# An LSTM step in which f, g and i each have a PSUM bank of their own

**Profiler page.** The page is one execution under the profiler, slowest core; times in us unless marked ns, Lnnn a source line. Parts: engine busy times, 40 slices in busy tenths (PEclk is TensorE's granted clock), DMA queues, the critical chain, the costliest instruction groups (busy, mean ns, idle before and its releaser), DMA issues.

```text
span 2131.5 us, 119953 instructions
## 1 busy us (share of the span) xinstructions
PE 1984.3 (93%) x46044; PEld 1885.9 (88%) x46044; DVE 1413.0 (66%) x9683; ACT 616.8 (29%) x4099; POOL 5.5 (0%) x8
## 2 busy tenths in 40 slices
PE   7999999999999999999999999999999999999997
PEld 7889898898898988989889889898898988988986
DVE  5666666666666666666666666666666666666666
ACT  2222222222222222222222222222222222222222
POOL 1000000000000000000000000000000000000000
DMA  2000000000000000000000000000000000000000
GB/s 81 0 0 0 0 0 0 0 0 0 0 0 0 0 0 0 0 0 0 0 20 0 0 0 0 0 0 0 0 0 10 0 0 0 0 0 0 0 9 4
DMA packets 1719, 6.63 MB, mean 3 GB/s; under 512 B 416, under 2 KB 672, under 8 KB 1568
## 3 DMA queue, kind: packets, MB, share of 16 engines
q1 hardware_dynamic: 1696, 6.30, 0.8%
HBM read 4.20 MB, written 2.10 MB: 3 GB/s over the span
## 4 chain that ended last, share of the span: by engine, by line
PE 84%; DVE 8%; issue 5%; ACT 2%; DVEq 0%; POOLq 0%; DMA 0%; SPq 0%; POOL 0%
PE xw_ps L241 21%; PE o_ps L235 13%; PE f_ps L219 11%; PE gi_ps L227 10%; PE gi_ps L219 10%; PE o_ps L211 6%; PE f_ps L227 6%; PE f_ps L200 4%; DVE c_ps L445 1%; DVE scan_in L438 1%; ACT tanh_c_ps L326 1%; DVE xw_whole L381 1%; PE f_ps L197 1%; DVE h_parts L457 1%; PE gi_ps L197 1%
## 5 line engine op out<-in xcount | busy, mean ns | idle before, releaser
L241 PE MATMUL xw_ps<-x_sb,wx_sb 128*128 (+1 forms) x2016 | 619.6, 403 | 97.1 <-DVE xw_whole L381 90.2
L241 PEld LDWEIGHTS xw_ps<-x_sb,wx_sb 128*128 128x128 f32 x2016 | 521.8, 321 | 103.5 <-issue 95.3
L316 ACT ACTIVATE tanh_f<-f_sum_ps 128x4 f32<-128x4 f32 x1024 | 177.3, 173 | 1230.9 <-DVE f_sum_ps L426 1230.9
L426 DVE TENSOR_REDUCE f_sum_ps<-f_ps 128x4 f32<-128x8 f32 x1024 | 179.0, 175 | 280.8 <-PE f_ps L227 262.0
L227 PE MATMUL gi_ps<-h_parts,w_hi 128*128 128x8 f16 x8184 | 361.3, 167 | 0.0
L219 PE MATMUL gi_ps<-h_parts,w_lo 128*128 128x4 f16 x8184 | 360.3, 166 | 0.0
L235 PE MATMUL o_ps<-h_parts,w_hi 128*128 128x2 f16 x8184 | 360.3, 166 | 0.0
L219 PE MATMUL f_ps<-h_parts,w_lo 128*128 128x2 f16 x4092 | 270.6, 170 | 41.4 <-DVE h_parts L457 10.6
L211 PE MATMUL o_ps<-xw_sb,ident 128*128 (+1 forms) x3072 | 296.5, 173 | 2.4
L219 PEld LDWEIGHTS gi_ps<-h_parts,w_lo 128*128 128x128 f16 x8184 | 297.4, 104 | 0.0
L227 PEld LDWEIGHTS gi_ps<-h_parts,w_hi 128*128 128x128 f16 x8184 | 297.4, 104 | 0.0
(11 more groups left out here) (57 smaller groups left out, 2670.4 us busy)
## 6 DMA issues: line engine op xcount, KB each, us to landing
x_sb<-x_p SPq DMA_DIRECT2D x1, 1984.0 KB, 11.1
wx_sb<-w_x SPq DMA_DIRECT2D x1, 1024.0 KB, 5.0
wh_sb<-w_h SPq DMA_DIRECT2D x1, 1024.0 KB, 6.8
out_p<-out_sb SPq DMA_DIRECT2D x1, 1020.0 KB, 4.0
out_p<-out_sb SPq DMA_DIRECT2D x1, 512.0 KB, 2.7
out_p<-out_sb SPq DMA_DIRECT2D x1, 448.0 KB, 2.5
out_p<-out_sb SPq DMA_DIRECT2D x1, 68.0 KB, 1.6
x_sb<-x_p SPq DMA_DIRECT2D x1, 64.0 KB, 4.7
```

The lines of the kernel that those rows point to most:

```text
L241: return pe.matmul(xw_ps[:, chunk * n * B:(chunk + 1) * n * B], w_tile(wx_sb, m, g, k), x_sb[:, ts, k, :], start=(k == 0), stop=(k == KD - 1))
L316: act.activation(tanh_f[:], f_sum, ACT.Tanh, scale=unscale_reg).then_inc(tanh_f_done, 1)
L426: dve.tensor_reduce(f_sum.rearrange("p (m b) -> p m b", b=B), f_ps[:, :, 0].rearrange("p m s b -> p m b s"), AX.X, ALU.add).then_inc(f_sum ...
```

**Starting point.**

| | before |
|---|---|
| median of three runs | 2131.4 us |
| the profiled execution's own time | 2133.41 us |
| its span in the profile | 2131.5 us |
| granted TensorE clock | 1.00 |
| TensorE busy (matmuls) | 1984.3 us, 93% |
| VectorE busy | 1413.0 us, 66% |
| ScalarE busy | 616.8 us, 29% |
| plain step, from one first weight load of f (1001.38 us) to the next (1003.33 us) | 1.95 us |
| idle time of TensorE before the input product, put down to VectorE's read of the input sums | 90.2 us |
| that read, of all 8 chunks at once | 484 ns |

**Computes.**

```python
def step(carry, xw_t):                  # xw_t = x_t @ Wx + b, for all t
    prev_h, prev_c = carry
    a = xw_t + prev_h @ Wh              # [2, 1024]: gates i, f, o, g
    i = sigmoid(a[:, :Hdim]); f = sigmoid(a[:, Hdim:2 * Hdim])
    o = sigmoid(a[:, 2 * Hdim:3 * Hdim]); g = tanh(a[:, 3 * Hdim:])
    next_c = f * prev_c + i * g
    next_h = o * tanh(next_c)
    return (next_h, next_c), next_h
out = x + hs                            # hs: next_h of every step
```

**Modification.** g and i leave their common bank. f and g each have a bank with both parts of h side by side, added up on VectorE as before, the sum of g now into SBUF; i has a bank laid out as o's, its three products go into the same columns, and ScalarE takes its tanh from that bank directly. The tanh of g writes two slots of the scan's input through a broadcast read, and the tanh of i the slot between them; the second copy of g's input sums is gone, and with it the fifth cut. In a step the order on TensorE is: low weights of f and g and high weights of i with the high part of h, then, behind the wait for the low part, f, g, the other two products of i, and o. The input sums are read out of PSUM in two halves, in the last two steps of the group in which they were made, instead of in the first step of the next. Declarations of banks and semaphores, and the prologue's use of them, are cut from the diff.

```diff
         f_bank = bank("f_ps")
-        gi_bank = bank("gi_ps")
+        g_bank = bank("g_ps")
+        i_bank = bank("i_ps")
         o_bank = bank("o_ps")
         f_sum_bank = bank("f_sum_ps")
-        gi_sum_bank = bank("gi_sum_ps")
         c_bank = bank("c_ps")
         tanh_c_bank = bank("tanh_c_ps")
         xw_ps = bank("xw_ps")
-        f_ps = f_bank[:, 0:M * 2 * B].rearrange("p (m j s b) -> p m j s b", m=M, j=1, s=2)
-        gi_ps = gi_bank[:, 0:M * 3 * 2 * B].rearrange("p (m j s b) -> p m j s b", m=M, j=3, s=2)
-        o_ps = o_bank[:, 0:M * B].rearrange("p (m j b) -> p m j b", m=M, j=1)
+        f_ps, g_ps = (a[:, 0:M * 2 * B].rearrange("p (m j s b) -> p m j s b", m=M, j=1, s=2) for a in (f_bank, g_bank))
+        i_ps, o_ps = (a[:, 0:M * B].rearrange("p (m j b) -> p m j b", m=M, j=1) for a in (i_bank, o_bank))
         f_sum = f_sum_bank[:, 0:N]
-        gi_sum = gi_sum_bank[:, 0:N * 3].rearrange("p (m j b) -> p m j b", m=M, j=3)
...
-        def gate_ps(m, g):
-
-            if g == F:
-                return f_ps[:, m]
-            if g == I:
-                return gi_ps[:, m, 1:2]
-            return gi_ps[:, m, 0:3:2]
-
         @block.tensor
         def _(pe):
-            def put_parts(ps, slots, r, u, start):
-
-                of = xw_sb[:, r, :, slots, u]
+            def put_two(ps, g, r, u, start):
+
+                of = xw_sb[:, r, :, g:g + 1, u]
                 pe.matmul(ps.rearrange("p m j s b -> p m j (s b)"), ident[:],
                           of[:, :, :, 0:2].rearrange("p m j s b -> p m j (s b)"),
                           start=start, stop=False, skip_group_check=True)
                 return pe.matmul(ps[:, :, :, 0], ident[:], of[:, :, :, 2], start=False, stop=not start,
                                  skip_group_check=True)
-            def put_f(r, u, start):
-                return put_parts(f_ps, slice(F, F + 1), r, u, start)
-
-            def put_gi(r, u, start):
-                return put_parts(gi_ps, slice(G, G_AGAIN + 1), r, u, start)
-
-            def put_o(r, u, start):
+            def put_one(ps, g, r, u, start):
                 for part in range(X_PARTS):
-                    mm = pe.matmul(o_ps, ident[:], xw_sb[:, r, :, O:O + 1, u, part], start=(start and part == 0),
+                    mm = pe.matmul(ps, ident[:], xw_sb[:, r, :, g:g + 1, u, part], start=(start and part == 0),
                                    stop=(not start and part == X_PARTS - 1), skip_group_check=True)
                 return mm
-            def low_weights(g):
+            def low_weights(ps, g):
                 for k in range(M):
                     for m in range(M):
-                        out = gate_ps(m, g)[:, :, 0]
-                        pe.matmul(out, w_tile(w_lo, m, g, k), h_parts[:, k, 0:1].to_broadcast(out.shape),
+                        pe.matmul(ps[:, m, 0, 0], w_tile(w_lo, m, g, k), h_parts[:, k, 0],
                                   start=False, stop=False, skip_group_check=True)
-            def high_weights(g):
+            def both_parts(ps, g):
                 for k in range(M):
                     for m in range(M):
-                        out = gate_ps(m, g).rearrange("p j s b -> p j (s b)")
-                        both = h_parts[:, k].rearrange("p s b -> p (s b)")
-                        mm = pe.matmul(out, w_tile(w_hi, m, g, k), both.unsqueeze(1).to_broadcast(out.shape),
+                        mm = pe.matmul(ps[:, m, 0].rearrange("p s b -> p (s b)"), w_tile(w_hi, m, g, k),
+                                       h_parts[:, k].rearrange("p s b -> p (s b)"),
                                        start=False, stop=(k == M - 1), skip_group_check=True)
                 return mm
-            def o_weights():
-                for w, part in ((w_lo, 0), (w_hi, 0), (w_hi, 1)):
-                    for k in range(M):
-                        for m in range(M):
-                            mm = pe.matmul(o_ps[:, m, 0], w_tile(w, m, O, k), h_parts[:, k, part],
-                                           start=False, stop=(part == 1 and k == M - 1), skip_group_check=True)
+            def one_part(ps, w, g, part, stop=False):
+                for k in range(M):
+                    for m in range(M):
+                        mm = pe.matmul(ps[:, m, 0], w_tile(w, m, g, k), h_parts[:, k, part],
+                                       start=False, stop=(stop and k == M - 1), skip_group_check=True)
                 return mm
...
                 pe.wait_ge(f_sum_done, t + 1)
-                put_f(r_next, u_next, True)
+                put_two(f_ps, F, r_next, u_next, True)
                 if inputs:
                     if u == 0:
-                        pe.wait_ge(xw_whole_done, r + AHEAD)
+                        pe.wait_ge(xw_whole_done, M * (r + AHEAD))
                     mm = input_product(u // KD, u % KD, bass.ds((r + AHEAD) * U + LAG, U), U)
-                    if u == U - 1:
+                    if u >= U - M:
                         mm.then_inc(xw_done, 1)
-                pe.wait_ge(gi_sum_done, t + 1)
-                put_gi(r_next, u_next, True)
+                pe.wait_ge(g_sum_done, t + 1)
+                put_two(g_ps, G, r_next, u_next, True)
+                pe.wait_ge(tanh_i_done, t + 1)
+                put_one(i_ps, I, r_next, u_next, True)
                 pe.wait_ge(tanh_o_done, t + 1)
-                put_o(r_next, u_next, True)
+                put_one(o_ps, O, r_next, u_next, True)
                 pe.wait_ge(h_hi_done, t + 1)
-                low_weights(F)
-                low_weights(G)
-                low_weights(I)
+                low_weights(f_ps, F)
+                low_weights(g_ps, G)
+                one_part(i_ps, w_hi, I, 0)
                 pe.wait_ge(h_lo_done, t + 1)
-                high_weights(F).then_inc(f_done, 1)
-                high_weights(G)
-                high_weights(I).then_inc(gi_done, 1)
-                o_weights().then_inc(o_done, 1)
+                both_parts(f_ps, F).then_inc(f_done, 1)
+                both_parts(g_ps, G).then_inc(g_done, 1)
+                one_part(i_ps, w_hi, I, 1)
+                one_part(i_ps, w_lo, I, 0, True).then_inc(i_done, 1)
+                one_part(o_ps, w_hi, O, 0)
+                one_part(o_ps, w_lo, O, 0)
+                one_part(o_ps, w_hi, O, 1, True).then_inc(o_done, 1)
...
             def gate_tanhs(t):
                 act.wait_ge(f_sum_done, t + 1)
                 act.activation(tanh_f[:], f_sum, ACT.Tanh, scale=unscale_reg).then_inc(tanh_f_done, 1)
-                act.wait_ge(gi_sum_done, t + 1)
-                act.activation(scan_gig.rearrange("p (m b) e -> p m b e", b=B),
-                               gi_sum.rearrange("p m j b -> p m b j"), ACT.Tanh, scale=unscale_reg)\
-                   .then_inc(tanh_gi_done, 1)
+                act.wait_ge(g_sum_done, t + 1)
+                act.activation(scan_g, g_sum[:].unsqueeze(2).to_broadcast(scan_g.shape), ACT.Tanh, scale=unscale_reg)\
+                   .then_inc(tanh_g_done, 1)
+                act.wait_ge(i_done, t + 1)
+                act.activation(scan_i, i_ps.rearrange("p m j b -> p (m j b)"), ACT.Tanh, scale=unscale_reg)\
+                   .then_inc(tanh_i_done, 1)
...
-            def input_whole(ps):
-                dve.scalar_tensor_tensor(out=xw_whole[:].rearrange("p c u b -> p c (u b)"), in0=ps,
+            def input_whole(ps, m):
+                half = slice(m * 4, m * 4 + 4)
+                dve.scalar_tensor_tensor(out=xw_whole[:, half].rearrange("p c u b -> p c (u b)"), in0=ps[:, half],
                                          scalar=scale_a[:, 0:1],
-                                         in1=bias_sb[:].unsqueeze(2).to_broadcast([P, C, UB]),
+                                         in1=bias_sb[:, half].unsqueeze(2).to_broadcast([P, 4, UB]),
                                          op0=ALU.mult, op1=ALU.add).then_inc(xw_whole_done, 1)
...
             def cut_part2(r):
                 dve.wait_ge(xw_part1_done, r + 1)
-                dve.tensor_tensor(input_part(r, 2), left, input_part(r, 1), ALU.subtract).then_inc(xw_part2_done, 1)
-
-            def g_again(r):
-                dve.wait_ge(xw_part2_done, r + 1)
-                again, g = (xw_sb[:, r, :, s].rearrange("p m u s b -> p m (u s b)") for s in (G_AGAIN, G))
-                dve.tensor_copy(again, g).then_inc(xw_cut, 1)
-
-            CUTS = [cut_part0, cut_left, cut_part1, cut_part2, g_again]
+                dve.tensor_tensor(input_part(r, 2), left, input_part(r, 1), ALU.subtract).then_inc(xw_cut, 1)
+
+            CUTS = [cut_part0, cut_left, cut_part1, cut_part2]
...
-            def add_gi(t):
-                dve.wait_ge(gi_done, t + 1)
-                dve.tensor_reduce(gi_sum.rearrange("p m j b -> p (m j) b"),
-                                  gi_ps.rearrange("p m j s b -> p (m j) b s"),
-                                  AX.X, ALU.add).then_inc(gi_sum_done, 1)
+            def add_g(t):
```

(68 more changed lines are left out.)

**Predicted.** A step was bounded by a 1.95 us ring from h through forget sums, VectorE, tanhs and scan back to h, with TensorE taking over after the change. 2131 + 179 - 99 gave about 2210 us; prediction 2205 us, between 2090 and 2270.

**Effect.** Change in run time: +23.1%.

| | before | after |
|---|---|---|
| median | 2130.96 us (4 runs, 2130.22 to 2131.66) | 2624.53 us (4 runs, 2622.32 to 2625.24) |
| ratio | | 1.2314, 95% interval 1.2293 to 1.2336 |
| span in the profile | 2131.5 us | 2623.4 us |
| mean of a plain looped step | 1.96 us | 2.16 us |
| mean of the long step, one in 16 | 3.55 us | 8.63 us |

The steps are the distances between consecutive starts of the high part of h on VectorE, over all 62 iterations; the instructions are counted in the built program, a matmul as two (weight load and product). The change is 23% slower. The two means account for it: 61 x (8.63 - 3.55) = 310 us and 931 x (2.158 - 1.963) = 182 us make 492 of 494 us.

What follows compares the result with a forecast made beforehand.

Steps and rivals of the forecast that it cites:

- A matmul whose operand address depends on the loop register: TensorE's puts and input matmuls: each costs the issuing sequencer about 0.1 us serially; twelve instead of nine add 0.3 us.
- TensorE's 0.2 us of slack: Looped step: gap between o's last put load and the next step's first load, which waits for h; predicted spent.
- The reading behind the price: Kernel before: nine register-addressed matmuls, about 0.1 us each, were taken to fill the 0.8 us from 1002.35 to 1003.13.
- Forty weight matmuls in place of 36: TensorE, each step: extra weight matmuls at 0.026 us each add another 0.1 us ahead of the puts, perhaps half hidden.
- 0.3 + 0.05 - 0.2: TensorE, per looped step: added puts, plus unhidden weight matmuls, less slack; the prediction gave about +0.18 us.
- f's path from h to the carry: The chain bounding a step, about 1.95 us: f's matmuls, add, tanh and carry stay where they were; no gain.
- the wide sum for i: Work beside the step-bounding chain; dropping it was predicted to gain that chain nothing.
- Reading the input sums in halves at the end of a group: Removes TensorE's wait in the step after each group's first, 3.56 us: 62 times 1.6, 99 us less.
- The strongest way to the other side: TensorE's sequencer runs ahead during the input product, added puts fit the slack: near 2040 us; chance of faster 0.23.
- 2131 + 179 - 99 = about 2210 us: Whole kernel: time before, plus 179 us over 992 looped steps, less 99 us from reading in halves.

**Why the prediction was wrong.**

The prediction was 2205 us in a range of 2090 to 2270 us; measured were 2624.53 us. The direction was right, the time was 420 us too low. The main cause of the measured outcome was not in its sum at all: **TensorE's loop had grown from about 1541 to about 1813 instructions an iteration, and its code no longer stayed on the chip from one iteration to the next.** At every one of the loop's 61 back edges TensorE stopped twice, for 281.0 us and 73.2 us in all; at one in the middle of the trace for 4.68 us and then for 1.14 us. The first step of an iteration took 8.63 us in the mean against 2.16 us for a plain one, which over the 61 back edges is 395 us. The DMA queue for instructions moved 10.32 MB instead of 0.28 MB.

That it is the number of instructions, and not the new handshakes or the order of work, five runs show. The kernel before, with nothing of the change but nine idle matmuls a step (about 1829 instructions), went from 2129.6 to 2438.69 us and moved 9.45 MB of instructions. The kernel before with the new handshakes alone, the input sums read in halves (still 1541), took 2052.85 us and had no stop. In the changed kernel the puts, the matmuls that bring the input sums into the banks, were made to read at addresses known when the kernel is built (about 1653, 2364.06 us): the first step of an iteration took 7.36 us. With five idle matmuls a step on top of that (1813 again, 2418.81 us) it took 8.25 us. With four matmuls a step taken away instead (1525) the stop was gone and the time fell by 348 us, to 2015.75 us. So in these programs the loop is kept at 1541 instructions and below, and fetched again at 1653 and above.

The Trainium skill, in "Runtime: NRT & Kernel Launch", section "Instruction fetch mechanics", says of a back edge like this one: "A taken branch whose target isn't in the current 2-page window forces a DMA fetch of the target page before execution can continue — an ifetch stall." The traces agree with the stall and with its 16 KiB blocks: the 613 packets more carried 10.04 MB, 16.4 KB each. They do not agree with the window: the Trainium skill makes a block 256 instructions there, and a loop of 1541 reaches back over more than two of them, yet it was not fetched again (0.28 MB). The Trainium skill also gives TensorE room for 2048 instructions there; a loop must not count on all of it, since here one of about 1653 was already fetched anew. In both the measurement decides; where between 1541 and 1653 the limit lies, and what sets it, no run shows.

Point by point:

- *A matmul whose operand address depends on the loop register costs the issuing sequencer about 0.1 us, one after the other; twelve in place of nine use up TensorE's 0.2 us of slack, and a looped step grows by about 0.18 us, 179 us in all.* Right in what sets the step, and near in size. A plain step went from 1.963 to 2.158 us in the mean, 0.195 us, 193 us over 992 steps. With the puts at fixed addresses and every matmul of the change kept, the plain step was 1.961 us again. With the addresses kept and twelve weight matmuls a step left out, it was still 2.12 us. The reading behind the price does not hold: the nine were said to fill the 0.8 us from f's put to o's in the kernel before, but at fixed addresses that stretch, now with twelve, still took 0.70 us, 0.50 us of it the input product's own weight loads. Nor is the price even: in the changed kernel f's two loads were 0.02 us apart, and the 0.40 us that fixed addresses saved in that stretch (1.10 us against 0.70) lay in the last six loads, those of i and o. That the sequencer works the addresses out one after the other fits these rows; no run shows it apart from the fit.
- *Forty weight matmuls in place of 36 add another 0.1 us ahead of the puts, half of it hidden.* The term was too large: leaving twelve weight matmuls a step out of the changed kernel gained 0.04 us a step in all. The terms as told, 0.3 + 0.05 - 0.2, also make 0.15 us a step and not 0.18.
- *f's path from h to the carry stays as it is, so dropping the wide sum for i brings nothing.* Right as far as the runs show it: with puts at fixed addresses a plain step took what it took before, 1.96 us.
- *Reading the input sums in halves at the end of a group takes away the long first step, 62 x 1.6 = 99 us.* The mechanism was right and the size a little off: this part alone, put into the kernel before, gave 2052.85 us, 77 us less. The long step went, but three steps of a group took 2.07 us instead of 1.96: 20 us given back. Only one of the three holds a half, and the step with the other half took 1.96 us, so what holds them is open.
- *The strongest way to the other side, that the sequencer runs ahead while the input product occupies TensorE, so that the added puts fit into the slack (2040 us).* It did not happen in full: i's three loads came 0.04 us apart, as at fixed addresses, but o's three 0.17 us apart, and the last came after the high part of h was ready, which then waited 0.27 us for TensorE.

The step that failed is thus the sum itself: "2131 + 179 - 99 = about 2210 us" took the loop's back edge as free, because it was free in the kernel before. What was there to be read was that TensorE's part of the iteration was about to gain 17 instructions a step, two for each of four weight matmuls and three for each of three puts (load, product and address), 272 in the 16 steps of an iteration; that this would pass a limit, no row of the kernel before tells. With the stop taken out of the changed kernel, by leaving out twelve matmuls a step (about 1429 instructions), it took 2205.85 us. That this is almost the 2205 us of the forecast is luck: the run also lacks the 0.04 us a step that those matmuls cost, some 40 us, so an estimate for the whole change without the stop is about 2245 us. That is still inside the range and still slower than the kernel before.

**What to carry to other kernels.**

When a change adds instructions to a hardware loop, count the instructions of one iteration on each engine before and after, and look at the instruction queue's bytes: if they grow with the number of iterations, the loop is being fetched again; here four matmuls a step decided over 348 us. Operand addresses that depend on the loop register can set the step, as they did here with 0.2 us; a run with fixed addresses prices them, and the same instructions in an unrolled stretch of the trace give a first sign. Idle time put down to "issue" at the same place of every iteration is a reason to look at the instruction queue, but not enough by itself: in the kernel before, 95.3 us on "issue" before the weight loads of the input product were the wait for VectorE's read, which the row of the matmuls names.

```profile
L241 PE MATMUL xw_ps<-x_sb,wx_sb 128*128 (+1 forms) x2016 | 619.6, 403 | 97.1 <-DVE xw_whole L381 90.2
L241 PEld LDWEIGHTS xw_ps<-x_sb,wx_sb 128*128 128x128 f32 x2016 | 521.8, 321 | 103.5 <-issue 95.3
```

Reading the input sums in halves needs nothing else of the change: alone it took the kernel from 2129.6 to 2052.85 us.

**What the runs showed of the hardware that was not expected.**

- The code of a TensorE loop of 1429, 1525 and 1541 instructions was fetched once (0.25 to 0.28 MB on the instruction queue); at 1653, 1813 and 1829 instructions it was fetched in every iteration (9.31 to 10.32 MB). The first step of an iteration then took 5.4 us more than a plain one at 1653 and 6.3 us more at 1813 (same kernel, fixed addresses), and 5.7 us more at 1829 in the kernel before: the stop is not a function of the count alone.
- The refetch shows as two stops: 4.68 and 1.14 us in the changed kernel, 3.28 and 1.95 us with fixed addresses at 1653 instructions.
- With register addresses, the three loads of o's put, the last of a step, took 0.34 us from the first to the last (0.44 us less the 0.10 us of one load), 0.17 us each; the three of i's put just before them took 0.08 us. At fixed addresses o's three took 0.06 us.
